# Flamingo block: value bias by VectorE, rectifier in place on ScalarE, first maximum ahead of hs

### What does this kernel compute?

```
q = layernorm(x)
qp = relu(q @ Wq + bias_q)
kp = relu(ctx @ Wk + bias_k)
vp = relu(ctx @ Wv + bias_v)                      # 375 x 256
logits = relu(qp @ kp.T) / sqrt(256) + mask
x = x + tanh(g_xattn) * relu(logits @ vp)
hs = layernorm(x)
Q, K, V = hs @ q_w + q_b, hs @ k_w + k_b, hs @ v_w + v_b
attn = softmax(Q @ K.T / sqrt(8))                 # 16 heads, 112 x 112
mla = (attn @ V) @ o_w + o_b
p = softmax(mla @ router_w + router_b)            # top 2 of 8 experts
x = x + tanh(g_ffn) * (hs + 0.3 * experts(mla, p))
```

### What was edited?

The bias of the values is no longer laid into PSUM by a matmul of ones with the bias row. VectorE adds it while it moves the values from PSUM to `vp`, and ScalarE then rectifies `vp` in place. ScalarE copies hs turned (`hsT`), which VectorE did. VectorE takes the first half of the softmax maximum at the end of the iteration before, ahead of `hs`. On TensorE the router's matmuls go behind the scores, and on VectorE the mask step goes ahead of the router's steps.

```diff
@@ tensor, iteration
-                    pe.wait_ge(s_vp_b, pos(i))
+                    pe.wait_ge(s_vb, pos(i))
...
-                    if d == 0:
-                        mm(o, one_r[:, 0:KP], bv_r[:], start=True, stop=False)
-                    mm(o, ctx_hi[:, u(0), d, c * KP:(c + 1) * KP], wv_hi[:, d, :], start=False, stop=False)
+                    mm(o, ctx_hi[:, u(0), d, c * KP:(c + 1) * KP], wv_hi[:, d, :], start=d == 0, stop=False)
...
-                if live(3) or live(4):
-                    pe.wait_ge(s_vp_b, i + 1)
-                if live(4):
-                    pe.wait_ge(s_route, route(b(4), R_OH))
-                    mm(pa[:, 1, P_EXP:P_EXP + E], tri[:, :], oh[:, u(4), :], start=True, stop=True)
-                    last = mm(pa[:, 1, P_EXP + E:P_EXP + 2 * E], one[:, :], oh[:, u(4), :], start=True, stop=True)
-                if live(3):
-                    pe.wait_ge(s_aoT_sb, b(3) + 1)
-                    last = mm(pa[0:S, 1, P_RT:P_RT + E], aoT[:, u(3), :], rwf[:, :], start=True, stop=True)
-                if live(3) or live(4):
-                    last.then_inc(s_rt, 1)
...
                     last.then_inc(s_sc, 1)
+                if live(3) or live(4):
+                    pe.wait_ge(s_vb, i + 1)
+                if live(4):
+                    pe.wait_ge(s_route, route(b(4), R_OH))
+                    mm(pa[:, 1, P_EXP:P_EXP + E], tri[:, :], oh[:, u(4), :], start=True, stop=True)
+                    last = mm(pa[:, 1, P_EXP + E:P_EXP + 2 * E], one[:, :], oh[:, u(4), :], start=True, stop=True)
+                if live(3):
+                    pe.wait_ge(s_aoT_sb, b(3) + 1)
+                    last = mm(pa[0:S, 1, P_RT:P_RT + E], aoT[:, u(3), :], rwf[:, :], start=True, stop=True)
+                if live(3) or live(4):
+                    last.then_inc(s_rt, 1)
...
                     if live(0):
-                        pe.wait_ge(s_vp_a, i + 1)
+                        pe.wait_ge(s_va, i + 1)
@@ scalar, iteration
-                if live(3):
-                    act.wait_ge(s_aoT, b(3) + 1)
-                    a(aoT[:, u(3), :], pm[1][:, 0:S], ACT.Copy).then_inc(s_aoT_sb, 1)
                 if live(2):
                     act.wait_ge(s_sub0, b(2) + 1)
                     a(probs[:, 0:8, :], probs[:, 0:8, :], ACT.Exp, scale=float(KPH) ** -0.5).then_inc(s_exp0, 1)
-                if live(0):
-                    act.wait_ge(s_vpa, i + 1)
-                    a(vp[:, u(0), 0:2, :].rearrange("p c n -> p (c n)"), pa[0:KP, 0, :], ACT.Relu).then_inc(s_vp_a, 1)
-                    act.wait_ge(s_vpb, i + 1)
-                    a(vp[:, u(0), 2, :], pa[0:KP, 1, 0:D], ACT.Relu).then_inc(s_vp_b, 1)
+                if live(3):
+                    act.wait_ge(s_aoT, b(3) + 1)
+                    a(aoT[:, u(3), :], pm[1][:, 0:S], ACT.Copy).then_inc(s_aoT_sb, 1)
+                if live(1):
+                    act.wait_ge(s_hsT, b(1) + 1)
+                    a(hsT[:, u(1), :, :].rearrange("p c s -> p (c s)"), pm[0][:, 0:DC * S], ACT.Copy).then_inc(s_hsT_sb, 1)
...
+                if live(0):
+                    act.wait_ge(s_va, i + 1)
+                    a(vp[:, u(0), 0:2, :], vp[:, u(0), 0:2, :], ACT.Relu).then_inc(s_vp_a, 1)
+                    act.wait_ge(s_vb, i + 1)
+                    a(vp[:, u(0), 2, :], vp[:, u(0), 2, :], ACT.Relu).then_inc(s_vp_b, 1)
@@ vector, rest_of_setup
-                v.tensor_scalar(one_r[:], con[:, 0:KP + 1], 0.0, 1.0, ALU.mult, ALU.add)
                 dve.wait_ge(s_gates, 16 * 3)
-                v.tensor_copy(bv_hi.bitcast(F32R), bv).then_inc(s_bv, 1)
-                dve.wait_ge(s_bv, 1)
-                v.tensor_tensor(bv_rest, bv, bv_hi, ALU.subtract).then_inc(s_bv, 1)
-                v.tensor_scalar(bv_top, bv_hi, con[:, 0:1], None, ALU.mult).then_inc(s_bv, 1)
-                dve.wait_ge(s_bv, 3)
-                v.scalar_tensor_tensor(out=bv_r[:], in0=bv_rest, scalar=con[:, 1:2], in1=bv_top,
-                                       op0=ALU.mult, op1=ALU.add).then_inc(s_bv, 1)
@@ vector, iteration
                 if live(2):
-                    largest(0)
                     dve.wait_ge(s_T0, pos(b(2)))
                     subtract(0, s_sub0)
-                if live(1):
-                    dve.wait_ge(s_hsT, b(1) + 1)
-                    v.tensor_copy(hsT[:, u(1), :, :].rearrange("p c s -> p (c s)"), pm[0][:, 0:DC * S]).then_inc(s_hsT_sb, 1)
                 if live(2):
-                    largest(1)
+                    largest(1, 2)
                     dve.wait_ge(s_T1, pos(b(2)))
                     subtract(1, s_sub1)
+                if live(0):
+                    dve.wait_ge(s_vpa, i + 1)
+                    v.tensor_tensor(vp[:, u(0), 0:2, :], pa[0:KP, 0, :].rearrange("p (c n) -> p c n", c=2),
+                                    bv[0:KP, :].unsqueeze(1).broadcast_to([KP, 2, D]), ALU.add).then_inc(s_va, 1)
+                    dve.wait_ge(s_vpb, i + 1)
+                    v.tensor_tensor(vp[:, u(0), 2, :], pa[0:KP, 1, 0:D], bv[0:KP, :], ALU.add).then_inc(s_vb, 1)
...
+                if live(0):
+                    dve.wait_ge(s_sc, i + 1)
+                    v.scalar_tensor_tensor(out=lgT[:, u(0), :, :].rearrange("p c s -> p (c s)"),
+                                               in0=pm[1][0:KP, 0:KC * S], scalar=0.0,
+                                               in1=maskT[:].rearrange("p c s -> p (c s)"),
+                                               op0=ALU.max, op1=ALU.add).then_inc(s_lgT, 1)
                 if live(4):
...
                     v.tensor_reduce(nmx[:, w, :], lg[:, w, :], AX.X, ALU.max, negate=True).then_inc(s_route, 1)
-                if live(0):
-                    dve.wait_ge(s_sc, i + 1)
-                    v.scalar_tensor_tensor(out=lgT[:, u(0), :, :].rearrange("p c s -> p (c s)"),
-                                               in0=pm[1][0:KP, 0:KC * S], scalar=0.0,
-                                               in1=maskT[:].rearrange("p c s -> p (c s)"),
-                                               op0=ALU.max, op1=ALU.add).then_inc(s_lgT, 1)
...
+                if live(1):
+                    largest(0, 1)
                 if live(0):
                     dve.wait_ge(s_rstd2, i + 1)
                     v.tensor_scalar(hs[:, u(0), :], x2[:, u(0), :], mv2[:, u(0), 0:1], rstd2[:, u(0), :],
                                     ALU.subtract, ALU.mult).then_inc(s_hs, 1)
```

More of the change, by code:

```diff
@@ L106, in flamingo_block @@
         bk = sb("bk", [128, DC])
-        bv_r = sb("bv_r", [128, D], F32R)
-        one_r = sb("one_r", [128, KP + 1], F32R)
+        bv = sb("bv", [128, D])
         maskT = sb("maskT", [KP, KC, S])
@@ L183, in flamingo_block @@
         fq_raw = free0[:, 0:DC * D].rearrange("p (c n) -> p c n", c=DC)
[L184 to L187, removed]
         wk = free0[:, 10 * D:12 * D].rearrange("p (c n) -> p c n", c=DC)
@@ L259, in flamingo_block @@
         s_setup = sem("s_setup")
-        s_bv = sem("s_bv")
         s_tanh = sem("s_tanh")
@@ L278, in flamingo_block @@
         s_vpb = sem("s_vpb")
+        s_va = sem("s_va")
+        s_vb = sem("s_vb")
         s_vp_a = sem("s_vp_a")
@@ L594, in value @@
                     o = pa[0:KP, c // 2, (c % 2) * D:(c % 2 + 1) * D]
-                    if d == 0:
-                        mm(o, one_r[:, 0:KP], bv_r[:], start=True, stop=False)
-                    mm(o, ctx_hi[:, u(0), d, c * KP:(c + 1) * KP], wv_hi[:, d, :], start=False, stop=False)
+                    mm(o, ctx_hi[:, u(0), d, c * KP:(c + 1) * KP], wv_hi[:, d, :], start=d == 0, stop=False)
                     mm(o, ctx_hi[:, u(0), d, c * KP:(c + 1) * KP], wv_lo[:, d, :], start=False, stop=False)
                     return mm(o, ctx_lo[:, u(0), d, c * KP:(c + 1) * KP], wv_hi[:, d, :], start=False, stop=d == DC - 1)
-                if static and i == 0:
-                    pe.wait_ge(s_bv, 4)
                 if live(0):
@@ L821, in _ @@
             last_aoT(X)
-            pe.wait_ge(s_vp_a, B)
+            pe.wait_ge(s_va, B)
             pe.wait_ge(s_avT_sb, X + 1)
@@ L832, in _ @@
             last.then_inc(s_qkv, 1)
-            pe.wait_ge(s_vp_b, B)
+            pe.wait_ge(s_vb, B)
             last_router(X)
@@ L922, in _ @@
             others = [
-                (gates[:], A["gates"], s_gates), (bk[:], A["bk"], s_gates), (bv, A["bv"].partition_broadcast(128), s_gates),
+                (gates[:], A["gates"], s_gates), (bk[:], A["bk"], s_gates), (bv[:], A["bv"].partition_broadcast(128), s_gates),
                 (wq[:], A["wq"].rearrange("(c p) n -> p c n", p=128), s_w), (bq[:], A["bq"], s_w),
@@ L956, in iteration @@
                     a(kpT[:, u(0), 1, :], pa[:, 1, 0:S2], ACT.Relu, bias=bk[:, 1:2]).then_inc(s_kpT, 1)
+                if live(2):
+                    act.wait_ge(s_sub0, b(2) + 1)
+                    a(probs[:, 0:8, :], probs[:, 0:8, :], ACT.Exp, scale=float(KPH) ** -0.5).then_inc(s_exp0, 1)
                 if live(3):
@@ L959, in iteration @@
```

(24 more changed lines are left out.)

### Where does the old version spend its time?

How to read it: one execution, slowest core, us unless ns; L and a number is a source line. 1 busy time by engine, 2 the same in 40 slices (tenths; PEclk the granted TensorE clock), 3 DMA queues, 4 the chain that set the end, 5 groups by cost and what they waited for, 6 DMA issues and landing times.

```text
span 747.2 us, 19886 instructions
## 1 busy us (share of the span) xinstructions
PE 664.2 (89%) x5701; PEld 581.3 (78%) x5702; DVE 479.1 (64%) x1551; ACT 410.4 (55%) x1029; POOL 378.7 (51%) x583
## 2 busy tenths in 40 slices
PE   1999999999999999999999998878999999999800
PEld 1889989989988988988988997437778788778700
DVE  4258888888888888888888887852333333333356
ACT  2367777777777776776777775533333333333300
POOL 2356677667677676676676675521323333333300
PEclk9999999999999999999999999997999999999955
DMA  6346511111111111111111100023443443444299
GB/s 180 119 162 222 176 43 60 33 39 60 33 39 60 33 39 60 33 39 60 33 39 56 37 16 11 11 61 116 147 152 134 146 140 135 141 143 150 90 273 317
DMA packets 50884, 71.65 MB, mean 96 GB/s; under 512 B 7588, under 2 KB 29986, under 8 KB 50722
## 3 DMA queue, kind: packets, MB, share of 16 engines
q1 hardware_dynamic: 32626, 44.55, 18.6%
q10 hardware_dynamic: 13152, 15.62, 6.4%
q0 software_dynamic: 5072, 11.08, 4.5%
HBM read 39.43 MB, written 16.19 MB: 74 GB/s over the span
## 4 chain that ended last, share of the span: by engine, by line
PE 75%; DMA 12%; issue 4%; SPq 3%; DVE 3%; ACT 1%; ACTq 1%; POOL 1%; POOLq 0%; DVEq 0%
PE pa L554 10%; PE sc L912 8%; PE sc L624 6%; PE pm L660 6%; PE pm L691 5%; PE pa L899 5%; PE pm L514 5%; DMA w<-w 4%; PE pm L668 4%; DMA y_d<-vp,kpT 4%; DMA pT<-y_d 4%; PE pa L708 4%; PE sc L531 3%; PE pa L599 3%; PE pa L597 3%
## 5 line engine op out<-in xcount | busy, mean ns | idle before, releaser
L1117 ACT ACTIVATE pT<-pa,b1T 128x128 f32<-128x128 f32 x252 | 71.8, 368 | 130.0 <-PE pa L899 130.0
L1665 POOL DMA_INDIRECT y_d<-vp,kpT x63 | 61.6, 978 | 150.1 <-DVE vp L1515 145.2
L912 PE MATMUL sc<-w,pT 128*128 x504 | 123.1, 388 | 1.4 <-issue 0.9
L912 PEld LDWEIGHTS sc<-w,pT 128*128 128x128 f32 x504 | 91.3, 191 | 16.8 <-issue 4.6
L1510 DVE TENSOR_TENSOR vp<-sc,b 128x256 f32<-128x256 f32 x63 | 26.8, 425 | 103.7 <-PE sc L912 103.7
L899 PEld LDWEIGHTS pa<-pT,w 128*128 128x128 f32 x504 | 64.6, 196 | 24.2 <-issue 19.5
L899 PE MATMUL pa<-pT,w 128*128 128x128 f32 x504 | 71.1, 285 | 10.1 <-DMA w<-w 8.5
L1601 POOL TENSOR_SCALAR kx_lo<-k_lo,con 128x112 fp32r<-128x112 f32 x124 | 68.2, 563 | 8.3 <-DVE k_lo L1276 7.1
L1592 POOL DMA_INDIRECT rows_d<-row,slots x56 | 55.6, 992 | 29.8 <-issue 24.9
L1196 DVE TENSOR_TENSOR pT<-sc,mx 112x896 f32<-112x896 f32 x60 | 65.5, 1092 | 2.9
L1189 DVE TENSOR_REDUCE mx<-sc 112x8 f32<-112x896 f32 x60 | 64.9, 1082 | 0.5
(11 more groups left out here) (269 smaller groups left out, 1634.8 us busy)
## 6 DMA issues: line engine op xcount, KB each, us to landing
w<-w SPq DMA_DIRECT2D x59, 256.0 KB
ctx_in<-in_ctx SPq DMA_DIRECT2D x32, 375.0 KB, 3.1
w<-in_w ACTq DMA_DIRECT2D x4, 2048.0 KB, 10.5
kpT<-rows_d SPq DMA_DIRECT2D x63, 65.0 KB, 1.9
xs<-in_x SPq DMA_DIRECT2D x32, 112.0 KB, 2.0
pT<-y_d SPq DMA_DIRECT2D x8, 448.0 KB, 6.1
out<-xb ACTq DMA_DIRECT2D x16, 224.0 KB, 6.1
vp<-y_d SPq DMA_DIRECT2D x4, 448.0 KB, 6.0
```

What stands on the lines that cost most here:

```text
L912: last = mm(pt[:, v1, 0:D], hT[:, v1, f, :], w2[:, bass.ds(e, 1), f, :].rearrange("p o f -> p (o f)"), start=f == 0, stop=f == FC - 1)
L1117: last = a(hT[:, v, f, :], pa[:, v, f * TILE:(f + 1) * TILE], ACT.Gelu, bias=b1T[:, bass.ds(e, 1), f:f + 1].rearrange("p o f -> p (o f)"))
```

### How fast was the old version?

| | |
|---|---|
| time, median of 3 runs | 748.32 us (745.0 to 749.07) |
| the profiled execution | 749.41 us, span 747.2 us |
| PE busy | 664.2 us (89%) |
| DVE busy | 479.1 us (64%) |
| ACT busy | 410.4 us (55%) |
| POOL busy | 378.7 us (51%) |

### Did it help?

New time over old: 1.0059, so slower.

The changed kernel takes 752.25 us (median of 8 runs, 749.64 to 755.41) against 748.0 us of the kernel before in the same session. The ratio is 1.0059, 95% interval 1.004 to 1.0078: it is 0.6% slower. A second session gave 752.87 against 749.14 us, 1.0056 (1.0038 to 1.0073).

What follows compares the result with a forecast made beforehand. TensorE was taken to bound the batch loop, 14.03 us a batch, about 30 batches; 0.35 us saved a batch (738 us alone) was eaten by waits, give or take 0.15 us, giving 749 us, range 738 to 757.

Steps and rivals of the forecast that it cites:

- TensorE sets the pace, and the three bias matmuls are worth 0.35 us a batch: Batch loop: TensorE 90% or more busy; removing three matmuls, 0.117 us apart, saves 10.5 us in all if nothing new waits.
- VectorE can carry the additions: Batch loop: VectorE, busy 11.8 of 14.0 us, can take two value additions and gives away a 0.38 us copy.
- hs comes about 0.9 us later and this fits: Batch loop: the first maximum delays hs about 0.9 us, but TensorE turned hs only 1.4 us after it was done.
- TensorE waits 0.2 to 0.3 us for xn: Batch loop: the later router chain makes xn late; ScalarE's following work, some 0.7 us later, costs another 0.1 to 0.2 us.
- About 30 batches times the loop's difference is the whole difference: Whole kernel: the change per batch, the 0.35 us eaten give or take 0.15 us, times 30 batches gives 746 to 753 us.
- The strongest way to slower: Batch loop: the delayed chain also holds up kx_lo, avT and hs, 0.3 us more a batch, 758 us; slower had 0.34.

### Why the prediction came out as it did

The forecast was no real change, 749 us with a range of 738 to 757. The kernel went from 748.0 to 752.25 us. The range holds it, but the kernel is slower by 0.59%, with an interval of 0.40 to 0.78%, so there is a small real change where none was forecast. With chances of 0.33, 0.33 and 0.34 for faster, same and slower, the forecast did not lean to a side. The main cause: the router's matmuls were moved behind the scores, and the mask step ahead of the router's steps, so the router's chain starts later, holds up ScalarE and VectorE, and makes TensorE wait 0.42 us in every batch of the full pipeline where the removed bias matmuls save 0.35 us. With this order alone put back in the changed kernel, the time was 749.09 us, no different from the old kernel. On top of it comes a loss behind the last batch, on average 2.5 us in two profiles, that was not forecast. That the number came so near is in part luck: the loss behind the last batch stands against 1.6 us won in the first five batches, and neither was in the sum.

- **TensorE sets the pace, and the three bias matmuls are worth 0.35 us a batch.** Right for the batch. With the bias matmuls alone taken out of the kernel before, and nothing in their place, a batch fell from 14.03 to 13.68 us. The kernel fell from 747.89 to 740.11 us, 7.8 us where the sum of the batches has 10.5.
- **VectorE can carry the additions.** Right for its busy time, but the order matters. The additions took 0.68 and 0.41 us (the forecast went by the 0.60 and 0.38 us of ScalarE's evictions). The forecast did not ask when VectorE comes to them. Put the router's matmuls ahead of the scores again in the changed kernel, and TensorE waits for the second addition: measured from the first softmax transposes of the batch, as a common mark, the router's matmuls start 0.36 us later than in the old kernel, a batch takes 14.04 us, and the kernel 749.09 us, ratio 1.0006 (0.9985 to 1.0028). Neither order lets the 0.35 us through; the late one costs another 0.05 us, and 0.16 us in the batches with the loop's jump.
- **hs comes about 0.9 us later and this fits.** Right in the loop, not behind the last batch (the last step below). It started 0.84 us later against the key products (1.13 us behind them instead of 0.29), and TensorE still found it ready: with the first maximum put back behind hs, the batch stayed at 14.09 us, and at 14.45 us where the loop jumps.
- **TensorE waits 0.2 to 0.3 us for xn, the normalised `x` of the next batch, and 0.1 to 0.2 us for what follows on ScalarE.** The mechanism was right, and the sum, 0.35 us give or take 0.15, was near the 0.42 us measured. In the batches with the loop's jump it was 0.1 us more. The split was not right: 0.16 us for xn, which started 3.96 us behind the mark of the batch where the forecast's sum gives 4.15, and 0.26 us for xnT (xn turned) and vx (the latent values). The second was mis-sized because it was put on ScalarE's queue alone. By the trace q_lo, the low part of the queries, on VectorE behind six late router steps, released vx (0.26 us of ScalarE's idle time), and the copy of xnT stood right behind q_lo. That the order alone does this is shown by the same move in the kernel before, with nothing else changed: a batch took 14.45 instead of 14.03 us and the kernel 761.58 instead of 747.89 us. The matmuls' move makes 1.31 us of the router's 1.42 us delay, the mask step some 0.1 us, by the rows of one batch.
- **About 30 batches times the loop's difference is the whole difference.** This step failed. In the loop 26 batches lost 2.6 us, within what was forecast. The prediction said nothing of the stages ahead of it and behind it. Behind it no batch follows to fill TensorE's time. The router's order lengthened the wait for avT, the attention output turned, from 0.59 to 1.19 us, and the maximum ahead of hs that for hs from 1.31 to 1.72 us. Alone, the longer wait for avT left the 16 matmuls of the bias fold at 1.92 us in two kernels, and the longer wait for hs in one, with a profile of each. Both together were followed by a granted clock of 0.50, and the fold took 3.40 and 3.64 us in two profiles. The clock was low for some 3.4 us in one and 6.8 us in the other, and the stage, from the last key products to the first expert tile, took 56.9 and 58.7 us against 55.3 us before. Ahead of the full pipeline, where the router has no work yet, the first five batches gave 1.6 us back.
- **The strongest way to slower: kx_lo, avT and hs are held up too, 0.3 us more a batch, 758 us.** It did not come in the loop: from the attention values to the next key products it stayed at 3.01 us. It came once, behind the last batch. Its 758 us lay just outside the stated range of 738 to 757.

What stays open: the stages behind the first expert tile, the group of matmuls with which the experts' work begins. Without the bias matmuls the first expert tile came 12.0 us earlier, but the time fell by 7.8 us only; with the router's order back it came 1.6 us earlier, and the time did not fall; with the first maximum put back behind hs it came 1.7 us later than in the old kernel and the time rose by 5.6 us. With that maximum back the clock stayed full behind the last batch, and the kernel was no faster than the changed one (753.45 us), so what the lost clock costs the whole kernel is not shown. In the profiles the stages behind the first expert tile last 240.2 and 241.2 us in the old kernel, 238.9 and 240.8 us in the changed one and 241.1 to 243.3 us in the four others, with no instruction changed in them; ahead of one group of matmuls TensorE waits there for the copies of expert weights, 8.5 us in all in one profile of the old kernel and 11.2 us in the other. Why they seem longer in the four others was not tried, and in the kernel without the bias the values that are routed differ too. That the clock falls because both waits come together rests on the profiles of six kernels, not on a run that changes the idle time alone. The move of the router's matmuls and that of the mask step were not tried apart, and what the batches with the loop's jump lose beyond the others, some 0.1 us, has no named wait.

### What carries over to other kernels?

When work is taken from the engine that sets the pace, follow the order of every other engine's list that was changed to make room: here a move of the router's few tiny matmuls by 1.3 us on TensorE cost more than the removed matmuls gave. A wait costs what the distances from a common mark say, not what the idle column says: 0.42 us here, where the columns had 0.15 and 0.20. And look separately at the stages where a pipeline fills and drains, because waits that the loop hides lie open there and can take the clock with them.

### What did the runs show of the hardware?

- Two short waits for other engines, as a pipeline drains, can be followed by a fall of TensorE's clock: 1.19 and 1.72 us of idle time with 1.28 us busy in 4.0 us, then 0.50 for some 3.4 us. In a second profile, with 1.18 and 1.72 us, it fell within the second wait and stayed at 0.50 for some 6.8 us. With 0.59 and 1.31 us, and 1.26 us busy in 3.0 us, the clock stayed at 1.00.
- VectorE's additions out of PSUM took 0.68 us for 512 and 0.41 us for 256 elements a partition. The Trainium skill, "VectorE: DVE Perf Modes", section "The TRN2 errata — SBUF-src ops pay a fixed extra latency per instruction", gives (N + 151) / 0.96 ns for an fp32 addition and 691 ns for 512 elements; an estimate by it for 256 is 424 ns. The trace agrees within 4%, though one operand lies in PSUM here.
- ScalarE's rectifier in place took 0.62 and 0.41 us, against 0.60 and 0.38 us for the same shapes out of PSUM: reading SBUF instead of PSUM made it no shorter.
